# The rounding of the graph weights, on GpSimd in place of ScalarE

## The diff under test

The rounding `rounded = fp16(weights + 1024)` of each of the eight tiles is issued on GpSimd, in a loop ahead of its wait for `live_ready`, and no longer on ScalarE. It waits for the same semaphore and raises the same one. On ScalarE the rounding had stood behind the squaring of its tile, and for the last tile behind the sum of the degrees.

```diff
@@ gpsimd
             low_h(0, 0)
             low_h(1, 1)
 
+            def round_weights(s):
+
+                pool.wait_ge(weights_ready, s + 1)
+                pool.tensor_scalar(rounded[:, s % 2], weights[:, s % 2], ROUNDER, None, ALU.add).then_inc(rounded_ready, 1)
+
+            for s in range(S):
+                round_weights(s)
             pool.wait_ge(live_ready, 1)
@@ scalar
-            def round_weights(s):
-
-                act.wait_ge(weights_ready, s + 1)
-                act.activation(rounded[:, s % 2], weights[:, s % 2], ACT.Copy, bias=ROUNDER).then_inc(rounded_ready, 1)
-
@@
             for s in range(S - 1):
                 square_edges(s)
-                round_weights(s)
                 turned_edges(s)
                 sum_degree(s)
             square_edges(S - 1)
             turned_edges(S - 1)
             sum_degree(S - 1)
-            round_weights(S - 1)
             act.wait_ge(col_v_ready, 2)
```

## What the kernel has to compute

```python
h = jnp.maximum(_layernorm(x, axis=-1), 0.0)
# inside the graph layer, n = 1024:
adj = (score0 > score1).astype(xp.dtype).reshape(n, n)
adj_sym = jnp.clip(adj + adj.T, 0.0, 1.0)
nmask = jnp.clip(adj_sym + jnp.eye(n, dtype=xp.dtype), 0.0, 1.0)
common = nmask @ nmask.T
max_common = common.max()
valid = adj_sym * (common > 1.0).astype(xp.dtype) > 0
struct = jnp.where(valid, common / max_common * common, 0.0)
W = adj * struct
deg = W.sum(axis=0)
dinv = jnp.where(deg > 0, deg ** (-0.5), 0.0)
Wn = dinv[:, None] * W * dinv[None, :]
xw = jnp.einsum('nbt,to->nbo', xp, weight)
out = jnp.einsum('sd,sbt->dbt', Wn, xw) + bias
# and then x + out, with the axes turned back
```

## The kernel as it stood

| what | value |
|---|---|
| time, median of 3 runs | 889.57 us (889.12 to 892.22) |
| time of the profiled execution | 890.62 us |
| its span in the profile | 888.4 us |
| TensorE busy in the span | 820.2 us (92%) |
| VectorE busy | 732.7 us (82%) |
| ScalarE busy | 445.4 us (50%) |
| GpSimd busy | 245.5 us (28%) |
| the eight roundings (line 552) | the first starts at 170.2 us, the last at 203.8 us |
| one rounding on ScalarE | 1057 ns (median) |

### One profiled run, no edit

How to read it: one execution, slowest core, us unless ns; L and a number is a source line. 1 busy time by engine, 2 the same in 40 slices (tenths; PEclk the granted TensorE clock), 3 DMA queues, 4 the chain that set the end, 5 groups by cost and what they waited for, 6 DMA issues and landing times.

```text
span 888.4 us, 14093 instructions
## 1 busy us (share of the span) xinstructions
PE 820.2 (92%) x4722; PEld 422.5 (48%) x4722; DVE 732.7 (82%) x1018; ACT 445.4 (50%) x583; POOL 245.5 (28%) x229
## 2 busy tenths in 40 slices
PE   2988858894999999999999999999999999999997
PEld 0333336442555555555555555554555554555553
DVE  5999987697887888888888888888778887888885
ACT  2777732696455444444445455445454544444450
POOL 2656572001122322222222222322223222222220
PEclk9999986997999999999999999999999999999999
DMA  9799990000122332222222223322233222222212
GB/s 360 281 318 341 367 368 0 1 1 1 47 97 105 112 116 96 97 95 96 95 95 97 96 96 118 117 97 97 95 117 115 101 95 97 95 96 95 95 48 95
DMA packets 28778, 109.99 MB, mean 124 GB/s; under 512 B 2865, under 2 KB 2993, under 8 KB 27697
## 3 DMA queue, kind: packets, MB, share of 16 engines
q1 hardware_dynamic: 28720, 109.13, 34.0%
HBM read 75.56 MB, written 33.55 MB: 123 GB/s over the span
## 4 chain that ended last, share of the span: by engine, by line
PE 77%; DVE 13%; issue 5%; ACT 3%; DMA 1%; POOL 0%; SPq 0%; DVEq 0%; ACTq 0%
PE ps L1071 64%; DVE halves L672 4%; PE ps L1052 3%; PE ps L1054 3%; PE ps L1053 3%; DVE halves L668 2%; DVE norms L660 2%; PE ps L994 1%; ACT edges_t L559 1%; DMA bias_sb<-in_L_gnn_bias_dram 1%; PE ps L986 1%; ACT weights L547 1%; DVE share L698 1%; PE ps L1021 1%; DVE mean_var L674 1%
## 5 line engine op out<-in xcount | busy, mean ns | idle before, releaser
L1071 PE MATMUL ps<-right,left 128*128 128x512 f16 x2688 | 593.0, 380 | 15.0 <-ACT left L514 10.8
L1071 PEld LDWEIGHTS ps<-right,left 128*128 128x128 f16 x2688 | 260.0, 98 | 320.7 <-issue 18.2
L432 POOL TENSOR_TENSOR h_lo<-h,h_hi 128x1024 f16<-128x1024 f32 x64 | 170.3, 2660 | 493.7 <-ACT h_hi L500 487.0
L514 ACT CAST left<-z 128x512 f16<-128x512 f32 x224 | 129.8, 616 | 195.7 <-DVE z L826 109.4
L839 DVE TENSOR_TENSOR left<-z,left 128x512 f16<-128x512 f32 x224 | 148.0, 683 | 22.9 <-ACT left L514 22.9
L864 DVE SCALAR_TENSOR_TENSOR result<-result,bias_sb,x 128x1024 f32<-128x1024 f32 (+1 forms) x65 | 138.0, 2124 | 0.1
L496 ACT ACTIVATE h<-x,norms 128x1024 f32<-128x1024 f32 x64 | 79.3, 1239 | 93.8 <-POOL h_lo L432 93.8
L953 PE MATMUL ps<-x,ident 128*128 128x512 f32 x188 | 86.2, 610 | 24.2 <-ACT x L460 24.2
L1052 PE MATMUL ps<-w_hi,h_hi 128*128 128x128 f16 x512 | 89.1, 219 | 0.1
L1053 PE MATMUL ps<-w_lo,h_hi 128*128 128x128 f16 x512 | 89.0, 219 | 0.0
L1054 PE MATMUL ps<-w_hi,h_lo 128*128 128x128 f16 x512 | 89.0, 219 | 0.0
(11 more groups left out here) (121 smaller groups left out, 592.7 us busy)
## 6 DMA issues: line engine op xcount, KB each, us to landing
x<-in_x_dram SPq DMA_DIRECT2D x32, 1024.0 KB, 7.3
x<-in_x_dram SPq DMA_DIRECT2D x64, 512.0 KB, 4.0
out_dram<-result SPq DMA_DIRECT2D x63, 512.0 KB, 2.9
x<-in_L_gnn_gumbel_dram SPq DMA_DIRECT2D x6, 1024.0 KB, 8.3
pairs<-in_L_gnn_gumbel_dram SPq DMA_DIRECT2D x2, 1024.0 KB, 7.9
out_dram<-result SPq DMA_DIRECT2D x2, 256.0 KB, 2.3
w_in<-in_adj_dram SPq DMA_DIRECT2D x1, 64.0 KB, 6.6
bias_sb<-in_L_gnn_bias_dram SPq DMA_DIRECT2D x1, 0.5 KB, 6.6
```

The costliest lines, as they stand in the source:

```text
L432: pool.tensor_tensor(h_lo[:, parity], h[:], h_hi[:, parity], ALU.subtract).then_inc(h_lo_ready, 1)
L514: act.copy(left[:, parity, k, 0], z[:, of]).then_inc(left_hi_ready, 1)
L1071: mm = pe.matmul(bank(BANK[k]), left[:, parity, k, left_part, i * P:i * P + P], right[:, right_half, i, RIGHT[k]], start=(k in OPENS and n ...
```

## Forecast, written ahead of the run

VectorE's 4.12 us a tile plus a GpSimd rounding of some 2.1 us was to set the loop: +6 to +14 us over seven tiles, less about 2 us behind the last, about +9 us: 899 us, 80% range 891 to 911 us.

## Timing with the edit

New time over old: 1.0077, so slower.

With the roundings on GpSimd the kernel takes 897.57 us (median of 8 runs, 894.25 to 898.5) against 889.97 us (8 runs) for the kernel before. The ratio, estimated from all the launches and not from the two medians, is 1.0077, with a 95% interval from 1.0061 to 1.0094, so the change costs 5.4 to 8.4 us. One of the 27 launches of the kernel before that stand beside the later experiments, and one of the ten launches with the last rounding back on ScalarE, took some 1100 us at a lower granted clock; the ratios leave both out, and so does that kernel's median of 892.26 us.

A forecast was written before the change was run, and what follows sets the result against it.

The forecast's parts named there:

- VectorE had nothing to spare: Weight-matrix loop: VectorE's own work is already 4.12 us a tile, against a tile period of 4.22 us set by ScalarE's roundings.
- the whole relief: Removing 1.06 us of ScalarE work a tile returns about 1 us in the loop, about 1 us more behind the last tile.
- The strongest way to the other side: GpSimd rounds in about 1 us, mostly under the PSUM product; relief brings 3 us: 886.5 us; faster by over 0.5%: 0.07.
- GpSimd and VectorE get in each other's way: Loop: VectorE's SBUF-only work stands still while GpSimd rounds; only the 1.22 us product out of PSUM can go on beside it.
- The length of a meeting: Loop: VectorE's SBUF-only work is held for GpSimd's whole rounding, some 2.1 us, adding 0.8 to 2.0 us a tile.
- the lower bound of 2 x 5.0 us: Loop: a tile's period becomes 5.0 us if the whole product is hidden under GpSimd's rounding, 6.2 us with no overlap.

## Afterwards

### Why the prediction was right about the loss and wrong about its parts

The forecast was 899 us, slower by over 0.5%, and the kernel took 897.57 us against 889.97. The direction and the size came out, but that the size came out so near is luck: one of its terms was too large, another was missing, and the two errors cancelled. Its sum doesn't quite close either: +6 to +14 us, less about 2 us, has its middle at +8 us and not at the +9 us that it wrote.

**The measured cause.** GpSimd's passes hold up VectorE's work in SBUF (4.0 us up to the degrees), and the last of them puts a start-up of GpSimd on the chain, in front of the maximum over the partitions (3.6 us). The figures are times of the stage that builds the weight matrix, from VectorE's first product (line 744) to the first operation on the degrees (line 789), and from there to the first scaling by the degrees (line 817), which opens the way to the 32 pairs. Over both the change costs 7.66 us (48.50 against 40.84), and the span grew by 7.7. The parts are these:

- With the roundings left out and nothing in their place, the scaling came 2.4 us earlier than before. That is what the relief of ScalarE gives.
- With eight passes of GpSimd added to that, of the rounding's kind and size but on other tiles, which nobody waited for, the degrees came 4.0 us later. Up to the eighth product six operations of VectorE were longer, together by 3.9 us, and the product was 3.88 us late.
- Real waiting for the roundings adds 1.8 us at the degrees (40.08 against 38.24). The trace with the change shows one wait of VectorE for a rounding, of 1.45 us, ahead of the second tile's parts.
- From the degrees to the scaling it is 8.42 us with the change and 4.24 us with no rounding at all, 4.2 us more. Of these 0.6 us lie ahead of the maximum's input, where the first operation on the degrees took 0.81 us in place of 0.17 beside the last pass. The other 3.6 us are the late maximum.

The sum is -2.4 + 4.0 + 1.8 + 0.6 + 3.6 = 7.6 us. It closes by construction, since each part is the difference of two neighbouring kernels; what supports the parts is that the stretched operations, the wait and the idle time stand in the traces one by one.

**VectorE had nothing to spare: right.** The prediction read 4.12 us of VectorE's work a tile under ScalarE's 4.22 and took the whole relief for about 2 us, one in the loop and one behind the last tile. Without roundings two tiles took 8.11 us, so VectorE's work is 4.06 us a tile, and the trace gives 1.8 us up to the degrees and 0.6 us behind them. The kernel took 886.36 us against 889.29, a difference whose interval just includes zero. The strongest way to the other side that the prediction named, with 3 us of relief and engines that hardly meet, had the relief nearly right and the rest wrong: a rounding took 2.77 us and not 1, and the engines met.

**GpSimd and VectorE get in each other's way: right in kind.** The prediction let VectorE's work on SBUF stand still while GpSimd rounds. Without roundings two tiles took 8.11 us, with passes that nobody waits for 9.54 us, and 9.85 with the change. With a DMA of 2.6 us to wait for in place of the passes they took 8.57 us, and the kernel 889.56 us against 889.29. So it is mainly the passes and not the waiting that slow the loop. The Trainium skill, SBUF — State Buffer, section "Who interferes with whom", says that a VectorE instruction with two inputs in SBUF contends with a GpSimd instruction that reads SBUF. By that rule, the trace agrees for the operations with two inputs: the f16 subtraction took 1.40 us in place of 0.69, and the product out of PSUM, with one input in SBUF, kept its 1.23 us although it started 0.13 us into a pass. The high part (line 756) was held as well, with one input: 1.26 us in place of 0.42.

**The length of a meeting: oversized, the first step that failed.** The prediction took the hold for the whole length of GpSimd's pass, as it had seen behind the stage, where a subtraction of 0.69 us took 2.61 beside a GpSimd subtraction of 2.40. It made of this 0.8 to 2.0 us a tile. The pass itself was longer than its estimate, 2.77 to 2.92 us for 2.1. But VectorE's work in the loop was held only at its beginning: a subtraction that started 0.33 us into the pass took 1.40 us, so it was free some 1.0 us into it, and in another pass the subtractions that started 1.36 and 2.08 us into it weren't stretched. A pass that met such work cost 0.7 to 0.84 us, and the first two of the eight stretched nothing. Two tiles took 9.85 us, just under the lower bound of 2 x 5.0 us. Up to the degrees the change lost 4.1 us, net of the relief there, where the prediction put its whole +9 us in the loop and the end behind it. The same page, in its section "SBUF: two separate sides", says that the loser is blocked for the whole instruction; with this pass it was not, and the measurement decides.

**The waiting and the start-up of the maximum: not in the sum, the second step that failed.** The prediction had no term for VectorE's wait for a rounding that takes longer (1.8 us) and none for what GpSimd does behind its last rounding. GpSimd was idle in this stage, but prepared: its configuration for the maximum over the partitions was changed at 143.7 us, behind its last earlier work, ahead of a wait of 61.8 us. The start-up has no row of its own in a trace; it is read from the idle time behind the change of configuration, and in the kernel before it passed unseen in that wait. With the roundings in between the change comes at 208.8 us, behind the last of them, and the maximum starts 6.17 us after that rounding and 5.45 us after its input is there. About 3.6 us of these lengthen the chain, since before the change VectorE took up the maximum 1.8 us after it was ready. Two kernels show the cause. With only the last rounding moved to GpSimd the loop was unchanged and the kernel took 893.03 us against 888.97. With only the last one moved back to ScalarE the loop was as slow as with the change, the maximum followed its input by 0.1 us, the scaling came 3.58 us earlier, and the kernel took 892.26 us against 889.29, so by the trace it lost 4.1 of the 7.66 us. The Trainium skill, GPSIMD Engine Reference, section "Instruction dispatch", has the first call of a freshly loaded GpSimd kernel pay approximately 6 us. By that rule, the trace agrees: 6.17 us idle with the change, 5.91 us with the last rounding alone on GpSimd.

### What to carry to other kernels

An engine that sits idle may be sitting ready: before giving GpSimd work ahead of a special instruction, look at where its configuration change stands in the trace and keep the start-up, some 6 us in these runs, under a wait, here by leaving the last piece of work to another engine. Work taken from the busiest engine brings only the distance to the next one (here from 4.22 to 4.06 us a tile), and with GpSimd as the taker VectorE paid some 0.7 to 0.84 us for each pass whose beginning met its work in SBUF. Compare an engine's busy time with its number of operations, since a stretched operation counts as busy: between 185 and 190 us VectorE showed 4.88 us before and after, with 7 operations and with 5. Over a whole tile it is surer still, as short stretches cut a tile at different places.

### What the runs showed of the hardware that was not expected

A GpSimd pass with one input, f32 to f16 over 128x1024, took 2.77 us, longer than a subtraction with two inputs of the same size, which took 2.14 us ahead of this stage and 2.22 to 2.40 us just behind it. VectorE could lengthen it in turn: where a pass nobody waited for was issued while a subtraction of VectorE was running, it took 3.25 us. A pass of 2.8 to 2.9 us held VectorE's subtractions at its beginning only, until 1.0 us into it, but the last one also held a very small operation at its end. In the kernel after, the first operation on the degrees, which takes 0.17 us in the kernel before (first line), stretches until the pass that runs from 205.83 to 208.75 is over:

```profile
203.89 0.17 DVE L789 TENSOR_SCALAR col_v<-degree 128x8 f32<-128x8 f32 x1 [2.47 <-ACT squares L566]
...
205.83 2.92 POOL L441 TENSOR_SCALAR rounded<-weights 128x1024 f16<-128x1024 f32 x1 [3.03 <-ACT weights L554]
...
207.97 0.81 DVE L789 TENSOR_SCALAR col_v<-degree 128x8 f32<-128x8 f32 x1 [0.40 <-ACT squares L568]
```

It is a scalar operation with one input, as is the high part (line 756), while the two-input subtractions passed in the second half of a pass. That a pass holds its reading side first and its writing side last would fit both, but no run here separates the two sides, so this stays open.
